# First layer of a two-layer decoder: a new order of all engines over neighbouring sequences, side chains further apart, PSUM banks dealt out anew

## The chip, the cores and the metric

The kernel runs on 1 core of one Trainium2 chip. The metric is the device time of one execution in microseconds, lower is better.

## What is computed

32 sequences of 128 tokens with 128 features go through two layers. Only the first three blocks of the first layer matter here; each is added to its input and normalised:

```
x = _layernorm(x + _L0_attn_ref(x, ...))          # 16 heads of 64, softmax, projection, own layer norm
x = _layernorm(x + _L0_xattn_ref(x, ctx_768, ...))
x = _layernorm(x + _L0_ffn_ref(x, ...))           # 8 experts, best 2, capacity 256
# cross block: v = x @ Wv.T + bv ; t = ctx @ Wt.T + bt
# out[i, j] = (v_i . t_j) / max(|v_i| |t_j|, 1e-8)
# expert block: probs = softmax(x @ Wg), top_k(2), place in the expert's list by a running count
```

The second layer has another attention, another cross block and another mixture of experts; the change doesn't touch it.

## The kernel before, in words

All data are float32. The first layer's attention, cross block and routing form one stage, worked sequence by sequence. Five instruction queues are written by hand: TensorE (PE), VectorE (DVE), ScalarE (ACT), GpSimd (POOL) and SyncE, which loads x and ctx. Each engine has a function `a_half(h)` that lists the steps of one **half step**; h(0) is the sequence whose attention is in its middle, h(1) the one after it, h(-1), h(-2) the ones before. So a half step holds steps of six sequences at different ages, and what an engine does is in order: a step that waits holds up all steps behind it on that engine. `Skewed.run` issues half steps -2 and up as straight code, then a loop over pairs, then the last half steps as straight code; its last argument says how far behind the oldest step is.

The steps, by the names used below:

- **Main path of one sequence**: x is turned (bank `xT`); q and k are projected for two head chunks at a time (`qk0` to `qk3`, `a_qk`, L1853); scores of 8 heads in two banks (`S00`, `S01`, then `S10`, `S11`, `a_scores`, L1883); DVE takes their maxima (`a_maxima`, L1120), ACT the exponentials with row sums (`a_exps`, L871), DVE the inverse sums (`a_inverse`, L1129), POOL multiplies (`a_normalise_probs`, L649, four per sequence, called norm00, norm01, norm10, norm11 here); PE turns the probabilities (`P00` to `P11`, `a_p_turn`), ACT copies `P00` and `P10` out of PSUM, DVE `P01` and `P11` (`a_p_copy`, L1103); PE multiplies with v (`v0`, `v1`, `O0`, `O1`, `a_outputs`, L1900) and projects (`Y`, `a_project`, L1907).
- **Normalisations**: DVE takes y out of `Y` with statistics (`a_project`, L1148), POOL the reciprocal root (`a_rsqrt`, FRONT), DVE `y_norm`; POOL MIDDLE; DVE `x1_norm` (L1114) gives x1.
- **Cross block**: x1 is turned (`x1T`), projected (`vT`, `x1_side`), then dot products with the text side (`D`, `dots`, L1922 and L1923); norms (`x1_norm2` on DVE, `x1_norm_of_v` on POOL), `cosine_norms` (L1171 and the reciprocal L1173), `cosines` (L1178, L1181, statistics); POOL BACK; DVE `x2_norm`; POOL keeps x2 (`a_keep`). The text side is `cT`, `tT`, `tn`, `tnr` (`a_ctx_turn`, `ctx_side`, `ctx_norm2`, `ctx_norm_row`).
- **Routing**: `x2T`, logits (`L`, `a_route`), `a_choose` in 13 small DVE steps with one exponential on ACT (`route_exp`), counts (`C`, `places`), five `a_list_rows` steps on DVE, and `a_spread_rows` on POOL: a copy and two indirect DMAs (L661, L666, L668).

PSUM has eight banks. `A_ORDER` is the order in which PE fills them in a half step, as (bank, name, how many sequences ahead). PE waits until the bank's use before it has been drained (`fill`), and for the banks whose copies it reads.

Of the kernel before, what the change touches and what calls it, by code (L numbers as in the profile page):

```python
# [11 lines left out]
B, T, D = 32, 128, 128  # L12
# [20 lines left out]
CHOOSING, PLACING = 9, 5  # L33
SOFTMAX = 4
# [147 lines left out]
def build(nc, x, ctx_768, L0_attn_w_q, L0_attn_w_k, L0_attn_w_v, L0_attn_w_proj, L0_attn_b_proj,  # L182
# [6 lines left out]
    with ExitStack() as ctx:  # L189
# [98 lines left out]
        def raw_qk(s, n):  # L288
# [127 lines left out]


        SETUP = BankUse([0] * BANKS, ["wvT", "wtT", "b1T"], 1)
        A_ORDER = [(4, "O1", -1), (0, "xT", 1), (2, "tT", 0), (5, "cT", 1), (0, "qk0", 1),
# [4 lines left out]
        AQ = Skewed(SETUP.after, A_ORDER, 2, -4)  # L424

        F0_ORDER = ["T0", "T1"]
        for e in range(E):
# [151 lines left out]
        def _(pool):  # L579
# [57 lines left out]
            def ctx_norm(s):  # L637
                taken(pool, AQ, "tn", s)
                nc.gpsimd.tensor_tensor(t_norm[:, 0:1], t_norm2[:, 0:1], half[:, 0:1], ALU.pow).then_inc(t_norm_ready, 1)

            def x1_norm_of_v(s):
                pool.wait_ge(v_norm2_ready, s.times(1, 1))
                nc.gpsimd.tensor_tensor(v_norm[:, 0:1], v_norm2[:, 0:1], half[:, 0:1], ALU.pow).then_inc(v_norm_ready, 1)

            def a_normalise_probs(s, g, par):

                pool.wait_ge(inv_sum_ready[g], s.times(2, par + 1))
                heads = probs[:, g, par * 4:par * 4 + 4, 0:T]
                nc.gpsimd.tensor_tensor(heads, heads, inv_sum[:, g, par * 4:par * 4 + 4].unsqueeze(2).broadcast_to([128, 4, T]),  # L649
                                        ALU.mult).then_inc(normed_probs_ready[g], 1)  # L650

            def a_keep(s):
                pool.wait_ge(x2_ready, s.times(1, 1))
                nc.gpsimd.tensor_tensor(X[:, s.times(1), :], x2[:, s.parity, :], ones[:], ALU.mult).then_inc(x2_kept, 1)

            def a_spread_rows(s):

                pool.wait_ge(x2_kept, s.times(1, 1))
                if s.start >= UNROLL:
                    pool.wait_ge(rows_spread[s.parity], s.halved(32))  # L660
# [14 lines left out]
            def a_half(h):  # L675
                a_biases(h(0))
                a_normalise_probs(h(0), 0, 0)
                a_rsqrt(h(-2), BACK)
                a_normalise_probs(h(0), 0, 1)
                a_rsqrt(h(-1), FRONT)  # L680
                a_keep(h(-2))
                a_normalise_probs(h(0), 1, 0)
                a_rsqrt(h(-1), MIDDLE)
                a_normalise_probs(h(0), 1, 1)
                ctx_norm(h(0))
                x1_norm_of_v(h(-1))
                a_spread_rows(h(-4))

            AQ.run(pool, a_half)

# [131 lines left out]
        def _(act):  # L822
# [52 lines left out]
            def a_x_turned(s):  # L875
                copy(AQ, "xT", s, xT[:, s.parity * T:(s.parity + 1) * T], lambda b: b[:, 0:T])

            def a_ctx_turned(s):
                copy(AQ, "cT", s, cT[:, 0:T], lambda b: b[0:CD, 0:T])
# [47 lines left out]
            def a_half(h):  # L927
                a_qk_copy(h(0), 2)
                a_x_turned(h(1))
                ctx_side(h(0))  # L930
                route_exp(h(-3))
                a_exps(h(0), 0, 0)
                a_ctx_turned(h(1))
                a_exps(h(0), 0, 1)
                a_qk_copy(h(1), 0)
                a_v_copy(h(0))
                a_exps(h(0), 1, 0)
                a_p_copy(h(0), 0)
                a_exps(h(0), 1, 1)
                a_qk_copy(h(1), 3)  # L940
                ctx_norm_row(h(-1))
                a_qk_copy(h(1), 1)
                x2_turned(h(-2))
                a_o_copy(h(0))
                x1_turned(h(-1))
                x1_side(h(-1))
                a_p_copy(h(0), 1)

            act.wait_ge(c_weights, 16 * 8)
            AQ.run(act, a_half)  # L950
# [149 lines left out]
        def _(dve):  # L1100
# [161 lines left out]

            def a_half(h):
                a_maxima(h(0), 0, 0)
                a_choose(h(-3), 0)
                a_maxima(h(0), 0, 1)
                a_choose(h(-3), 1)
                a_o_copy(h(-1))
                cosine_norms(h(-2))
                a_choose(h(-3), 2)  # L1270
                a_inverse(h(0), 0, 0)
                cosines(h(-2))
                a_choose(h(-3), 3)
                a_maxima(h(0), 1, 0)
                a_choose(h(-3), 4)
                a_inverse(h(0), 0, 1)
                a_maxima(h(0), 1, 1)
                a_choose(h(-3), 5)
                a_project(h(-1))
                a_choose(h(-3), 6)  # L1280
                x2_norm(h(-2))
                a_choose(h(-3), 7)
                a_choose(h(-3), 8)
                a_list_rows(h(-4), 0)
                a_inverse(h(0), 1, 0)
                a_choose(h(-3), 9)
                a_list_rows(h(-4), 1)
                a_p_copy(h(0), 0)
                y_norm(h(-1))
                a_choose(h(-3), 10)  # L1290
                a_inverse(h(0), 1, 1)
                a_list_rows(h(-4), 2)
                x1_norm(h(-1))
                a_choose(h(-3), 11)
                a_list_rows(h(-4), 3)
                a_choose(h(-3), 12)
                a_v_copy(h(0))
                ctx_norm2(h(0))
                a_p_copy(h(0), 1)
                a_list_rows(h(-4), 4)  # L1300
                x1_norm2(h(-1))
                a_route_logits(h(-2))
                ctx_norm_columns(h(0))


# [513 lines left out]
        def _(pe):  # L1819
# [127 lines left out]
            places = staged(places)  # L1947

            def a_half(h):
                a_outputs(h(-1), 1)  # L1950
                a_x_turn(h(1))
                ctx_side(h(0))
                a_ctx_turn(h(1))
                a_qk(h(1), 0)
                a_scores(h(0), 1)
                a_project(h(-1))
                a_v(h(0), 0)
                places(h(-4), AQ, a_chosen, SOFTMAX + CHOOSING)
                a_qk(h(1), 2)
                a_p_turn(h(0), 0, 0)  # L1960
                a_p_turn(h(0), 0, 1)
                a_qk(h(1), 3)
                ctx_norm_row(h(-1))
                a_qk(h(1), 1)
                x2_turn(h(-2))
                a_outputs(h(0), 0)
                x1_turn(h(-1))
                a_v(h(0), 1)
                x1_side(h(-1))
                ctx_norm2(h(0))  # L1970
                a_p_turn(h(0), 1, 0)
                a_p_turn(h(0), 1, 1)
                dots(h(-1))
                a_route(h(-2))
                a_scores(h(1), 0)

            AQ.run(pe, a_half)

# [312 lines left out]
```

## Time and profile before

| | us |
|---|---|
| median of 3 runs | 2075.62 (2075.02 to 2076.31) |
| the profiled execution's own time | 2071.83 |
| span of its profile | 2070.0 |

| engine | busy us, whole span |
|---|---|
| PE (matmuls) | 1666.8 |
| PEld (weight loads) | 1265.3 |
| DVE | 1555.1 |
| ACT | 1242.7 |
| POOL | 1197.4 |

Busy time is the sum of an engine's instructions. It doesn't say which engine bounds the stage: the queues are in order, so the idle time ahead of an instruction and what ended it have to be read from the timeline. PEld is the weight load that runs beside PE. In a timeline a row's duration may overlap the start of the next row, so the distance of two starts is the better price of a step. The stage that the change touches ends at about 690 us; the expert block and the second layer come after it.

### The profile page before, as it was taken

The numbers are of one execution on the slowest core, as the hardware profiler recorded it, in microseconds if no ns is written. First come the engines' busy times: TensorE is split into PE (matmuls) and PEld (weight loads), VectorE is DVE, ScalarE is ACT, GpSimd is POOL, SyncE is SP. The second block draws the span as 40 slices with busy tenths as digits, with TensorE's granted clock in tenths as the row PEclk, the third lists the DMA queues.
The fourth block names the chain that finished last, engine by engine and source line by source line (L and its number), as shares of the span: only waits on it lengthen the run. The fifth ranks groups of instructions, "written<-read, shape, count | busy, mean of one in ns | idle before, by whom it ended". The sixth has DMA issues, their size and how long they took to land.

```text
span 2070.0 us, 47661 instructions
## 1 busy us (share of the span) xinstructions
PE 1666.8 (81%) x13589; PEld 1265.3 (61%) x13590; DVE 1555.1 (75%) x4805; ACT 1242.7 (60%) x4663; POOL 1197.4 (58%) x1953
## 2 busy tenths in 40 slices
PE   3988988988987477888888888888888888588880
PEld 2777777777775455565665665666655666456660
DVE  1677777777776336888988888888889888566667
ACT  2666666666664236777777777777777777322220
POOL 2455655556554246666767667667667664246661
PEclk9999999999998678999999999999999999589995
DMA  6200000000000123000000000000000000011114
GB/s 193 59 11 13 14 12 12 14 10 14 15 11 8 49 54 107 9 15 10 15 14 8 14 13 10 14 12 11 14 9 15 14 6 7 21 40 50 48 45 123
DMA packets 76611, 58.51 MB, mean 28 GB/s; under 512 B 20928, under 2 KB 68192, under 8 KB 76256
## 3 DMA queue, kind: packets, MB, share of 16 engines
q1 hardware_dynamic: 55280, 33.11, 5.7%
q0 software_dynamic: 8448, 17.35, 3.7%
q10 hardware_dynamic: 12784, 6.94, 1.1%
q8 instruction: 36, 0.59, 0.1%
q14 instruction: 63, 0.52, 0.1%
HBM read 35.83 MB, written 19.44 MB: 27 GB/s over the span
## 4 chain that ended last, share of the span: by engine, by line
POOL 18%; issue 16%; PE 13%; DVE 11%; ACT 2%; DMA 1%; POOLq 0%; DVEq 0%; ACTq 0%; SPq 0%
POOL r_norm L719 7%; PE bank L1822 4%; PE bank L2231 3%; PE bank L2243 3%; POOL probs L733 3%; POOL lists L759 2%; DVE norm L1420 2%; POOL picked L711 2%; DVE x L1389 2%; ACT probs L976 2%; DVE probs L1472 1%; POOL d_rstd L699 1%; PE bank L2043 1%; POOL null_p L739 1%; POOL staged_x L748 1%
## 5 line engine op out<-in xcount | busy, mean ns | idle before, releaser
L976 ACT ACTIVATE probs<-probs,neg_top 128x130 f32<-128x130 f32 (+1 forms) x1024 | 397.8, 396 | 36.9 <-DVE neg_top L1480 28.1
L1822 PE MATMUL bank<-ident,probs 128*128 128x128 f32 x1624 | 270.5, 298 | 106.2 <-DVE probs L1472 32.0
L1822 PEld LDWEIGHTS bank<-ident,probs 128*128 128x128 f32 x1624 | 204.4, 155 | 201.5 <-issue 80.4
L719 POOL TENSOR_TENSOR r_norm<-norm,minus_half 128x16 f32<-128x16 f32 x64 | 188.4, 2944 | 109.2 <-DVE norm L1426 106.0
L1103 DVE COPY pT<-bank 128x512 f32<-128x512 f32 (+2 forms) x272 | 155.3, 571 | 118.9 <-PE bank L1822 118.0
L976 ACT ACTIVATION_READ_ACCUMULATOR probs<-probs,neg_top 128x1 f32 x1024 | 198.3, 194 | 0.0
L871 ACT ACTIVATE probs<-bank,neg_top 128x128 f32<-128x128 f32 x512 | 179.7, 370 | 0.0
L2043 PE MATMUL bank<-d_wkv,xT 128*128 128x512 f32 x256 | 161.3, 717 | 17.3 <-ACT xT L859 17.3
L859 ACT ACTIVATE pT<-bank 128x512 f32<-128x512 f32 x192 | 114.7, 597 | 82.5 <-PE bank L1822 82.3
L649 POOL TENSOR_TENSOR probs<-probs,inv_sum 128x512 f32<-128x512 f32 x128 | 133.1, 1040 | 41.7 <-DVE inv_sum L1129 40.8
L733 POOL TENSOR_TENSOR probs<-probs,inv_sum 128x512 f32<-128x512 f32 x128 | 131.6, 1049 | 22.8 <-DVE inv_sum L1505 22.8
L1079 ACT ACTIVATE o<-o 128x512 f32<-128x512 f32 x72 | 45.4, 630 | 150.7 <-DVE o L1731 150.7
L1120 DVE TENSOR_REDUCE neg_top<-bank 128x4 f32<-128x512 f32 x128 | 86.6, 679 | 50.2 <-PE bank L1883 50.0
L1103 DVE COPY oT<-bank 128x512 f32<-128x512 f32 x136 | 93.1, 684 | 33.6 <-PE bank L1822 30.7
L1853 PE MATMUL bank<-xT,a_wq 128*128 128x128 f32 x512 | 106.6, 291 | 13.9 <-DVE pT L1103 12.2
L871 ACT ACTIVATION_READ_ACCUMULATOR probs<-bank,neg_top 128x1 f32 x512 | 108.6, 212 | 0.0
L1853 PE MATMUL bank<-xT,a_wk 128*128 128x128 f32 x512 | 101.0, 280 | 0.0
L1822 PE MATMUL bank<-ident,x 128*128 128x128 f32 x128 | 43.1, 337 | 70.6 <-DVE x L1114 44.5
L757 POOL TENSOR_TENSOR pool_waits<-ones 1x1 f32<-1x1 f32 x32 | 6.1, 191 | 153.5 <-DVE list_to L1585 153.5
L1853 PEld LDWEIGHTS bank<-xT,a_wq 128*128 128x128 f32 x512 | 79.5, 195 | 21.4 <-issue 17.8
L859 ACT ACTIVATE qkT<-bank 128x512 f32<-128x512 f32 x130 | 78.4, 606 | 20.4 <-PE bank L1853 20.2
L1420 DVE TENSOR_REDUCE norm<-oT 128x8 f32<-128x512 f32 x128 | 86.5, 678 | 5.3 <-ACT oT L1000 5.3
(344 smaller groups left out, 5055.8 us busy)
## 6 DMA issues: line engine op xcount, KB each, us to landing
f_w<-in_L_ffn_W SPq DMA_DIRECT2D x32, 256.0 KB, 5.5
probs<-lists SPq DMA_DIRECT2D x72, 64.5 KB, 1.8
f_w<-results_of ACTq DMA_DIRECT2D x16, 256.0 KB, 3.8
ctx_in<-in_ctx SPq DMA_DIRECT2D x64, 48.0 KB, 1.7
xin<-in_x SPq DMA_DIRECT2D x32, 64.0 KB
rows_in<-t_b SPq DMA_DIRECT2D x1, 2048.0 KB, 12.4
xin<-X SPq DMA_DIRECT2D x32, 64.0 KB
t_b<-in_L_ffn_b SPq DMA_DIRECT2D x1, 2048.0 KB, 10.3
```

The lines of the kernel that those rows point to most:

```text
L649: nc.gpsimd.tensor_tensor(heads, heads, inv_sum[:, g, par * 4:par * 4 + 4].unsqueeze(2).broadcast_to([128, 4, T]), ALU.mult).then_inc(norm ...
L719: nc.gpsimd.tensor_tensor(r_norm[:, at], norm2[:, at], minus_half[:, at], ALU.pow).then_inc(r_norm_ready[w], 1)
L733: nc.gpsimd.tensor_tensor(heads, heads, inv_sum[:, g, par * 4:par * 4 + 4].unsqueeze(2).broadcast_to([128, 4, T]), ALU.mult).then_inc(norm ...
L859: drained(use, name, nc.scalar.activation(out, src(b), func, **kw))
L871: done = nc.scalar.activation(probs[:, g, k, 0:T], b[:, j * T:(j + 1) * T], ACT.Exp, bias=neg_top[:, g, k:k + 1], accum_out=row_sum[:, g, ...
L976: done = nc.scalar.activation(probs[:, unit % 2, k, first:], sims[:, unit % 2, k, first:], ACT.Exp, bias=neg_top[:, unit, k:k + 1], accum_ ...
L1103: drained(use, name, nc.vector.tensor_copy(out, src(b)))
L1120: nc.vector.tensor_reduce(neg_top[:, g, par * 4:par * 4 + 4], b[:, :].rearrange("p (j k) -> p j k", j=4), AX.X, ALU.max, negate=True).then ...
L1420: nc.vector.tensor_reduce(norm2[:, n * UNIT:(n + 1) * UNIT], squares[n % 2].rearrange("p (h d) -> p h d", d=HD), AX.X, ALU.add).then_inc(d ...
L1822: return nc.tensor.transpose(out, src, ident[0:k, 0:k])
L1853: done = nc.tensor.matmul(b[:, (2 * c + k) * T:(2 * c + k + 1) * T], w[:, (2 * n + c) * 128:(2 * n + c + 1) * 128], xT[:, s.parity * T:(s. ...
L2043: filled(DQ, f"{w}{half}", nc.tensor.matmul(b[:, :], srcT[:, s.parity * T:(s.parity + 1) * T], weights[:, at + half * BANK:at + (half + 1) ...
```

## The change

Only the order of steps in the first layer's five `a_half` functions and `A_ORDER` are changed; the steps themselves are the same. The oldest step is now five sequences behind and not four, so the stage has 39 half steps instead of 38.

```diff
-        A_ORDER = [(4, "O1", -1), (0, "xT", 1), (2, "tT", 0), (5, "cT", 1), (0, "qk0", 1),
...
-                   (5, "P11", 0), (3, "D", -1), (7, "L", -2), (6, "S00", 1), (1, "S01", 1)]
-        AQ = Skewed(SETUP.after, A_ORDER, 2, -4)
+        A_ORDER = [(0, "xT", 1), (4, "O1", -1), (2, "vT", -2), (0, "qk0", 1), (4, "S10", 0), (2, "S11", 0),
+                   (3, "D", -2), (7, "Y", -1), (1, "cT", 0), (5, "v0", 0), (1, "tT", 0), (6, "C", -5), (7, "qk2", 1),
...
+                   (3, "x2T", -2)]
+        AQ = Skewed(SETUP.after, A_ORDER, 2, -5)
             def a_half(h):
                 a_biases(h(0))
                 a_normalise_probs(h(0), 0, 0)
-                a_rsqrt(h(-2), BACK)
+                x1_norm_of_v(h(-2))
                 a_normalise_probs(h(0), 0, 1)
                 a_rsqrt(h(-1), FRONT)
-                a_keep(h(-2))
                 a_normalise_probs(h(0), 1, 0)
                 a_rsqrt(h(-1), MIDDLE)
                 a_normalise_probs(h(0), 1, 1)
+                a_rsqrt(h(-2), BACK)
+                a_keep(h(-2))
                 ctx_norm(h(0))
-                x1_norm_of_v(h(-1))
-                a_spread_rows(h(-4))
+                a_spread_rows(h(-5))
```

On ACT `route_exp(h(-4))` and the copies of `vT` (`x1_side(h(-2))`) now stand ahead of the first exponentials; the copies of `qk0`, `cT` and `tT` stand later. The three engines that the prediction speaks of:

**TensorE, the end of a half step.** Before: from the turn of x2 (`ident,x`) and `O0` to the first scores of the next sequence; the second `ident,x` is the turn of x1.

```order
L1822 MATMUL bank<-ident,x 128x128
L1900 MATMUL bank<-pT,v 64x128 x8
L1822 MATMUL bank<-ident,x 128x128
L1859 MATMUL bank<-a_wv,xT 128x512
L1917 MATMUL bank<-x1T,c_wvT 64x128
L1869 MATMUL bank<-ones,tT 128x1
L1822 MATMUL bank<-ident,probs 128x128 x8
L1922 MATMUL bank<-tT,vT 128x128
L1923 MATMUL bank<-ones,vT 128x1
L1932 MATMUL bank<-c_wg,x2T 128x8
L1883 MATMUL bank<-qkT 128x128 x8
L1900 MATMUL bank<-pT,v 64x128 x8
```

Now, from `v1` to the `vT` of the next half step; the first `ident,x` is the turn of x1, the second that of x2:

```order
L1859 MATMUL bank<-a_wv,xT 128x512
L1869 MATMUL bank<-ones,tT 128x1
L1822 MATMUL bank<-ident,probs 128x128 x8
L1822 MATMUL bank<-ident,x 128x128
L1932 MATMUL bank<-c_wg,x2T 128x8
L1883 MATMUL bank<-qkT 128x128 x8
L1822 MATMUL bank<-ident,x 128x128
L1822 MATMUL bank<-ident,xin 128x128
L1900 MATMUL bank<-pT,v 64x128 x8
L1917 MATMUL bank<-x1T,c_wvT 64x128
```

The turn of x1 moved from ahead of `v1` to behind the turns of the probabilities, and `vT`, which reads it, moved into the next half step; `D` follows there behind the scores.

**VectorE, the steps that lead to the copy of `P01` (`pT<-bank`).** Before, from the first list rows:

```order
L1241 SCALAR_TENSOR_TENSOR place<-bank,next_row 128x8
L1242 TENSOR_TENSOR place<-bank,next_row 128x8
L1243 TENSOR_TENSOR next_row<-next_row,bank 128x8
L1244 TENSOR_TENSOR next_row<-next_row,bank 128x8
L1129 RECIPROCAL inv_sum<-row_sum 128x4
L1203 TENSOR_REDUCE best_two<-rest 128x1
L1247 TENSOR_TENSOR place<-place,hot 128x16
L1103 COPY pT<-bank 128x512
L1114 TENSOR_SCALAR y<-y,d_mean_var,d_rstd 128x128
```

Now, from the third inverse sum:

```order
L1129 RECIPROCAL inv_sum<-row_sum 128x4
L1241 SCALAR_TENSOR_TENSOR place<-bank,next_row 128x8
L1242 TENSOR_TENSOR place<-bank,next_row 128x8
L1243 TENSOR_TENSOR next_row<-next_row,bank 128x8
L1244 TENSOR_TENSOR next_row<-next_row,bank 128x8
L1178 TENSOR_TENSOR cosine<-bank,cosine 128x128
L1181 TENSOR_TENSOR cosine<-cosine,x 128x128
L1107 BN_STATS d_stats<-cosine 128x6
L1108 MEMSET wait_here 1x1
L1109 BN_AGGR d_mean_var<-d_stats 128x2
L1210 SCALAR_TENSOR_TENSOR rest<-hot,score_p 128x8
L1103 COPY pT<-bank 128x512
```

The cosine steps (L1178, L1181, statistics) stood ahead of the maxima of the second score half; now they, and the two rows of `cosine_norms` a little above, stand between y's statistics (L1148) and the copy of `P01`.

**GpSimd, the end of a half step.** Before, from norm10 on:

```order
L649 TENSOR_TENSOR probs<-probs,inv_sum 128x4x128
L623 TENSOR_TENSOR d_var_eps<-d_mean_var,eps 128x1
L626 TENSOR_TENSOR d_rstd<-d_var_eps,minus_half 128x1
L649 TENSOR_TENSOR probs<-probs,inv_sum 128x4x128
L639 TENSOR_TENSOR t_norm<-t_norm,half 128x1
L643 TENSOR_TENSOR v_norm<-v_norm,half 128x1
L661 TENSOR_TENSOR staged_x<-X,ones 128x128
L666 TENSOR_TENSOR pool_waits<-ones 1x1
L668 DMA rows_in<-staged_x,list_to 65536x128 x2
```

Now, from norm11 on:

```order
L649 TENSOR_TENSOR probs<-probs,inv_sum 128x4x128
L623 TENSOR_TENSOR d_var_eps<-d_mean_var,eps 128x1
L626 TENSOR_TENSOR d_rstd<-d_var_eps,minus_half 128x1
L654 TENSOR_TENSOR X<-x,ones 128x128
L639 TENSOR_TENSOR t_norm<-t_norm,half 128x1
L661 TENSOR_TENSOR staged_x<-X,ones 128x128
L666 TENSOR_TENSOR pool_waits<-ones 1x1
L668 DMA rows_in<-staged_x,list_to 65536x128 x2
L634 TENSOR_TENSOR x_bias<-xin,a_bp 128x128
L635 TENSOR_TENSOR x_beta<-xin,a_beta 128x128
```

v's norm left this place for one behind norm00; BACK and the keeping of x2 came here, ahead of the row issue (L661 to L668) and of the next sequence's biases.

## Rows read from the trace of the kernel before

**Rows 1.** Windows, 200 to 300 us: PE, PEld, DVE, ACT, POOL busy (instructions), granted clock, DMA, GB/s.

```profile
200.00:300.00 100.00, 89.74 (x800) 73.12 (x798) 77.50 (x297) 65.38 (x266) 59.05 (x100) 1.00 0.04 12
```

**Rows 2.** Instructions of line 1148: count, duration, first and last start.

```profile
L1148 DVE TENSOR_TENSOR y<-bank,x_bias x32: 277/278/292, 63.4 to 664.1; 128x128 f32<-128x128 f32 x32
```

**Rows 3.** TensorE's timeline, one sequence: start us, us, instruction, idle before and releaser.

```profile
424.74 1.09 PE L1900 MATMUL bank<-pT,v 128*64 128x128 f32 x16
...
426.03 0.43 PE L1864 MATMUL bank<-cT,c_wtT 96*64 96x128 f32 x2
...
426.54 0.41 PE L1853 MATMUL bank<-xT,a_wq 128*128 128x128 f32 x2
...
427.55 1.16 PE L1883 MATMUL bank<-qkT 64*128 64x128 f32 x16
428.64 2.05 PE L1907 MATMUL bank<-a_wp,oT 128*128 128x128 f32 x16
...
433.06 1.09 PE L1822 MATMUL bank<-ident,probs 128*128 128x128 f32 x8 [0.17 <-DVE y L1148]
...
435.73 0.46 PE L1853 MATMUL bank<-xT,a_wq 128*128 128x128 f32 x2 [0.46 <-DVE pT L1103]
...
436.89 1.09 PE L1900 MATMUL bank<-pT,v 128*64 128x128 f32 x16
439.27 0.33 PE L1822 MATMUL bank<-ident,x 128*128 128x128 f32 x1 [1.28 <-DVE x L1114]
439.44 1.04 PE L1859 MATMUL bank<-a_wv,xT 128*128 128x512 f32 x2
...
442.10 0.48 PE L1922 MATMUL bank<-tT,vT 64*128 64x128 f32 x2
...
442.63 0.39 PE L1932 MATMUL bank<-c_wg,x2T 128*128 128x8 f32 x2
...
444.05 1.09 PE L1900 MATMUL bank<-pT,v 128*64 128x128 f32 x16
```

**Rows 4.** VectorE's timeline, the same sequence.

```profile
427.10 0.95 DVE L1173 RECIPROCAL cosine<-cosine 128x128 f32<-128x128 f32 x1
...
429.20 1.05 DVE L1181 TENSOR_TENSOR cosine<-cosine,x 128x128 f32<-128x128 f32 x1
...
430.72 0.20 DVE L1230 TENSOR_SCALAR score_p<-score_exp,first_of 128x8 f32<-128x8 f32 x1
...
432.73 0.28 DVE L1148 TENSOR_TENSOR y<-bank,x_bias 128x128 f32<-128x128 f32 x1
...
433.51 0.34 DVE L1114 TENSOR_SCALAR x<-cosine,d_mean_var,d_rstd 128x128 f32<-128x128 f32 x1
...
434.11 0.16 DVE L1241 SCALAR_TENSOR_TENSOR place<-bank,next_row 128x8 f32<-128x8 f32 x1
...
434.40 0.17 DVE L1129 RECIPROCAL inv_sum<-row_sum 128x4 f32<-128x4 f32 x1
...
434.90 0.68 DVE L1103 COPY pT<-bank 128x512 f32<-128x512 f32 x1
...
438.24 0.98 DVE L1114 TENSOR_SCALAR x<-y,d_mean_var,d_rstd 128x128 f32<-128x128 f32 x1 [0.75 <-POOL d_rstd L626]
```

**Rows 5.** GpSimd's timeline, the same sequence.

```profile
423.81 0.55 POOL L643 TENSOR_TENSOR v_norm<-v_norm,half 128x1 f32<-128x1 f32 x1 [1.15 <-DVE v_norm L1165]
...
427.97 0.47 POOL L634 TENSOR_TENSOR x_bias<-xin,a_bp 128x128 f32<-128x128 f32 x1
...
429.06 1.04 POOL L649 TENSOR_TENSOR probs<-probs,inv_sum 128x512 f32<-128x512 f32 x1 [0.23 <-DVE inv_sum L1129]
...
438.09 1.04 POOL L649 TENSOR_TENSOR probs<-probs,inv_sum 128x512 f32<-128x512 f32 x1
```

**Rows 6.** VectorE's timeline, the last list row of the stage.

```profile
686.23 0.16 DVE L1258 CAST list_to<-row_now 128x2 uint32<-128x2 f32 x1
```

**Rows 7.** GpSimd's timeline, the last row issue of the stage.

```profile
690.16 0.99 POOL L668 DMA_INDIRECT rows_in<-staged_x,list_to  x1 [0.30 <-issue]
```

More of the change, by code:

```diff
@@ L929, in a_half @@
                 a_x_turned(h(1))
+                route_exp(h(-4))
+                x1_side(h(-2))
+                a_exps(h(0), 0, 0)
+                a_exps(h(0), 0, 1)
+                a_ctx_turned(h(0))
+                a_exps(h(0), 1, 0)
+                a_v_copy(h(0))
                 ctx_side(h(0))
[L931 to L934, printed above, removed]
+                a_exps(h(0), 1, 1)
+                a_p_copy(h(0), 0)
                 a_qk_copy(h(1), 0)
[L936 to L939, printed above, removed]
                 a_qk_copy(h(1), 3)
                 ctx_norm_row(h(-1))
+                a_o_copy(h(0))
                 a_qk_copy(h(1), 1)
+                a_p_copy(h(0), 1)
+                x1_turned(h(-1))
                 x2_turned(h(-2))
[L944 to L947, printed above, removed]
             act.wait_ge(c_weights, 16 * 8)
@@ L1264, in a_half @@
                 a_maxima(h(0), 0, 0)
-                a_choose(h(-3), 0)
+                a_choose(h(-4), 0)
                 a_maxima(h(0), 0, 1)
-                a_choose(h(-3), 1)
+                a_choose(h(-4), 1)
                 a_o_copy(h(-1))
+                a_maxima(h(0), 1, 0)
+                a_choose(h(-4), 2)
+                a_inverse(h(0), 0, 0)
+                a_maxima(h(0), 1, 1)
+                a_choose(h(-4), 3)
+                x1_norm2(h(-2))
+                a_choose(h(-4), 4)
@@ L1269, in a_half @@
+                a_inverse(h(0), 0, 1)
+                a_choose(h(-4), 5)
+                a_project(h(-1))
+                a_choose(h(-4), 6)
                 cosine_norms(h(-2))
-                a_choose(h(-3), 2)
-                a_inverse(h(0), 0, 0)
+                a_choose(h(-4), 7)
+                a_inverse(h(0), 1, 0)
+                a_list_rows(h(-5), 0)
                 cosines(h(-2))
-                a_choose(h(-3), 3)
-                a_maxima(h(0), 1, 0)
-                a_choose(h(-3), 4)
@@ L1276, in a_half @@
[L1276 to L1287, printed above, removed]
+                a_choose(h(-4), 8)
                 a_p_copy(h(0), 0)
@@ L1289, in a_half @@
                 y_norm(h(-1))
-                a_choose(h(-3), 10)
+                a_list_rows(h(-5), 1)
+                a_choose(h(-4), 9)
                 a_inverse(h(0), 1, 1)
-                a_list_rows(h(-4), 2)
+                a_list_rows(h(-5), 2)
                 x1_norm(h(-1))
-                a_choose(h(-3), 11)
-                a_list_rows(h(-4), 3)
-                a_choose(h(-3), 12)
+                a_choose(h(-4), 10)
+                a_list_rows(h(-5), 3)
+                a_choose(h(-4), 11)
@@ L1297, in a_half @@
+                a_list_rows(h(-5), 4)
+                a_choose(h(-4), 12)
                 a_v_copy(h(0))
+                x2_norm(h(-2))
                 ctx_norm2(h(0))
                 a_p_copy(h(0), 1)
-                a_list_rows(h(-4), 4)
-                x1_norm2(h(-1))
-                a_route_logits(h(-2))
+                a_route_logits(h(-3))
                 ctx_norm_columns(h(0))
@@ L1949, in a_half @@
             def a_half(h):
+                a_x_turn(h(1))
                 a_outputs(h(-1), 1)
-                a_x_turn(h(1))
-                ctx_side(h(0))
-                a_ctx_turn(h(1))
+                x1_side(h(-2))
                 a_qk(h(1), 0)
                 a_scores(h(0), 1)
+                dots(h(-2))
                 a_project(h(-1))
+                a_ctx_turn(h(0))
                 a_v(h(0), 0)
-                places(h(-4), AQ, a_chosen, SOFTMAX + CHOOSING)
+                ctx_side(h(0))
+                places(h(-5), AQ, a_chosen, SOFTMAX + CHOOSING)
                 a_qk(h(1), 2)
@@ L1963, in a_half @@
                 ctx_norm_row(h(-1))
+                a_outputs(h(0), 0)
                 a_qk(h(1), 1)
-                x2_turn(h(-2))
-                a_outputs(h(0), 0)
-                x1_turn(h(-1))
                 a_v(h(0), 1)
-                x1_side(h(-1))
                 ctx_norm2(h(0))
@@ L1972, in a_half @@
                 a_p_turn(h(0), 1, 1)
-                dots(h(-1))
-                a_route(h(-2))
+                x1_turn(h(-1))
+                a_route(h(-3))
                 a_scores(h(1), 0)
+                x2_turn(h(-2))
             AQ.run(pe, a_half)
```

5 rows, old and new, of the table A_ORDER are left out of this document.

## The prediction

> **What bounds the kernel now.** I read the windows first, for the stage that the change touches: TensorE's matmuls fill 89.7 of 100 us at the full granted clock (1.00, 2.4 GHz), VectorE 77.5, ScalarE 65.4, GpSimd 59.1 [rows 1]. So TensorE is nearest to its limit, and no engine is full. Next the rhythm: y is taken out of its bank 32 times, first at 63.4 and last at 664.1 us, 600.7 us for 31 distances [rows 2]. In the middle a half step lasts 444.05 - 424.74 = 19.31 us [rows 3]. Then TensorE's timeline for where its tenth is lost: 1.28 us ahead of the turn of x1, which waits for VectorE's x1; 0.46 ahead of `qk1`, which waits until VectorE has copied `P01` out of bank 1; 0.17 ahead of `P00`, which waits for y to leave bank 7 [rows 3]. Together 1.91, so TensorE's own work is 17.4 us a half step; its rows overlap by up to 0.1 at each such start, which makes 17.1 at the least. None of the three is a lack of speed of VectorE: its queue is in order, and what TensorE waits for stands behind other work.
>
> Last, VectorE beside GpSimd. The same operation of line 1114 takes 0.34 us alone and 0.98 when it starts at 438.24, beside the normalisation that GpSimd started at 438.09 and ends at 439.13; the sum of cosine and x1 takes 1.05 beside the one of 429.06, and ends 0.15 after it [rows 4, 5]. A VectorE operation that works from SBUF to SBUF stands still while GpSimd normalises. A copy out of PSUM does not: 0.68 at 434.90. So a price on VectorE depends on what GpSimd does at that moment, and a new order changes prices.
>
> **The change part by part.** No instruction is added to or taken from a sequence; what changes is who waits. The three waits above go: the turn of x1 now comes after the turns of the probabilities, some 4 us later in the half step; `qk1` has bank 3, drained early by the cosine; `P00` follows `v0` in bank 5, whose copy on ScalarE ends before TensorE arrives. In exchange the cosine, which stood ahead of y, now stands between y and the copy of `P01`. `O0` waits for that copy, and all of TensorE's queue waits behind `O0`. This is the late step now, and I follow the chain once round, from the start of `S1`, the second scores:
>
> - TensorE to y: `S1` 1.09 (427.55 to 428.64), `D`, newly in between, 0.53 (442.10 to 442.63), `Y` 2.05 [rows 3]. y starts at 3.7.
> - y with its statistics 0.78 (432.73 to 433.51) [rows 4]: 4.5.
> - The first cosine operation works from SBUF to SBUF and meets a normalisation. norm00 can't start before 2.1 (the scores end at 1.16, a maximum over a bank is as long as the bank's copy, 0.68, an inverse sum 0.17), v's root of 0.55 stands behind it, and then norm01, each 1.04 [rows 4, 5]: norm01 runs from about 3.9 to 4.95 and holds the cosine to 5.0. Its reciprocal 0.95 [rows 4]: 6.0.
> - One choice step and the third inverse sum, 0.3 (their like, at 430.72 and 434.40, take 0.20 and 0.17 and overlap); four list rows 0.29 (434.11 to 434.40); cosine out of the bank 0.3, as y at 432.73 [rows 4]: 6.9. The inverse sum has released norm10, 6.5 to 7.55, which holds the sum with x1 to 7.7, by the 0.15 seen above. Statistics 0.47 (0.78 less y's 0.3), a choice step 0.1, the copy of `P01` 0.68: 9.0.
> - TensorE starts 0.15 after such a copy (434.90 + 0.68, then 435.73) [rows 3, 4]: `O0` at 9.1.
> - TensorE back to the next `S1`: `O0` 1.09; `qk1` and one turn 1.16 (435.73 to 436.89); the other turn 0.17 (439.27 to 439.44); `v1`, `tn`, `P10`, `P11`, `L`, `S0` and `vT` 4.61 (439.44 to 444.05) less `D` 0.53; `O1` and the turn of x 1.29 (424.74 to 426.03); `qk0` 1.01 [rows 3]. Sum 8.8.
>
> One round is 17.9 us, with 0.5 to 0.8 of idle TensorE ahead of `O0`. By the same count three other waits come within 0.3 us of binding: `P11` behind norm11, the scores of the next sequence behind the copy of `v1`, and `S11` behind ScalarE's copies of `vT`, which stand behind the choice's exponential. So there is no cover left beyond 17.9, and a VectorE that is later by 0.3 lengthens all at once.
>
> The two holds are the unknown of this round. Below: neither happens, the round falls to 17.1, where TensorE's own work is the limit. Above: each lasts a whole normalisation, 0.5 more for the first and 0.3 more for the second: 18.7. I take 17.9, since the rows show holds that last to the end of the normalisation and no further.
>
> One more operation decides how long the first hold is: the 128x8 scaling of the expert scores, 0.20 alone [rows 4], which in the new order falls into norm00; no row shows that pairing. Held to norm00's end it delays the second inverse sum and norm01 as counted above; not held, norm01 would end some 0.25 earlier and the round would take 17.65. I count it as held, since line 1114, also a scale by a scalar, was held. The Trainium skill, SBUF — State Buffer, "Who interferes with whom", says that the form of operation (a scale by a scalar) can take both ports, and that whichever of VectorE and GpSimd starts second then waits until the other is through. By that rule the round is 17.9; by the plain row 17.65, 8 us less in the whole.
>
> **GpSimd's queue.** Behind norm11 stand now BACK, the keeping of x2, t's root, then the row issue and the biases. x2 leaves VectorE at about 13.7 after `S1` (`P01` 9.0, y's normalisation 1.4, x1 held to norm11's end at 12.2, choice steps 0.5, the copy of `v1` 0.6, x2 0.34); keeping 0.47, as long as a bias; the root and the row issue 4.16 (423.81 to 427.97); two biases of 0.47 [rows 5]: norm00 is free to start at 19.3, that is 1.4 after the next `S1`, and it's wanted at 2.1. Covered. If it were later, v's root could still slip to 4.4, another 0.7.
>
> **The end of the stage.** One more half step. For the last sequence a row issue, 3.6 (4.16 less the root's 0.55) [rows 5], now stands ahead of v's root on GpSimd, and the 13 choice steps of sequence 30, about 0.2 each [rows 4], stand ahead of the logits of sequence 31 on VectorE, 2.6. Before, both ran beside other work. I add 6.2, an estimate between 0 (all beside the chain from the last y at 664.1 to the last list row at 686.23 and the last row issue at 690.16) and 10 [rows 2, 6, 7].
>
> **Sum.** 31 distances shorter by 19.3 - 17.9 = 1.4 are 43.4; less 6.2 are 37.2. The profiled execution took 2071.8 (span 2070.0 and 1.8 around it) and would take 2034.6; the median of the runs shown is 3.8 above it, so I forecast 2075.6 - 37.2 = 2038.4, rounded 2038. What a measurement of this kernel can tell from no change is about 0.2%, 4 us.
>
> **The rivals.**
> - TensorE back to back: the holds stay away and `O0` doesn't wait. For it: only 0.5 to 0.8 are to be won. 17.1 a round, 68 less 6: 2014. Chance 0.10.
> - VectorE's whole queue becomes the bound: it is 77.5% busy with holds that a new order may make longer, and the loop from `S1` over the rest of VectorE's half step, the choice's exponential and the copies of `vT` back to `S1` ends only 0.3 before the other. With both holds at their upper bound 18.7: 19 less 6: 2063. Chance 0.11.
> - The waits only move: `O0` takes back what the three waits gave, and a round of 19.05 to 19.25 leaves no change, 2074 to 2080. Chance 0.04. Against it: the copy of `P01` would have to end 1.3 later than counted.
> - Slower, through GpSimd's queue: the row issue now stands behind the keeping of x2, which waits for the latest part of VectorE's half step; the next sequence's four normalisations and v's root wait behind it. It costs nothing until norm00 is 1.4 later than counted, and from there the round grows one for one; a round of 19.3 is reached at 2.8 late. At 2.9 the round is 19.4: 3 and 6 more, 2085. For it: two indirect DMAs whose time on GpSimd isn't fixed. Against: the loop over this queue, from x2 to norm00 5.6, norm00 and v's root 1.6, from the cosine at 4.5 to x2 9.2, is 16.4 of 17.9. Chance 0.06.
>
> **How the numbers follow.** The forecast, a round between 17.6 and 18.4, has 0.69. Faster by over 0.2% are the forecast and the first two rivals, 0.90; within 0.2% the third, 0.04; slower the fourth, 0.06. The range leaves out the last two and the far ends of the first two: 2016 (a round of 17.2) to 2060 (18.6).
>
> **What would show it.** Right: PE has no wait for x1 ahead of its turn, one ahead of `O0` of 0.5 to 1 us that ends with VectorE's copy of `P01`; a half step of 17.9; line 1181 still near 0.8 to 1.0; GpSimd idle ahead of norm00; the last row issue about 37 us earlier than 690. Wrong: `S1` or `P11` as the late step, a half step above 18.7, or GpSimd without idle time ahead of norm00.

## The result, and the profile after

The changed kernel took 2029.76 us in the median of 4 runs (2028.40 to 2032.56), the kernel before beside it 2075.97 (2075.02 to 2077.12): a ratio of 0.9779, 95% interval 0.9762 to 0.9796, 46 us faster. The profiled execution of the changed kernel took 2032.56 us with a span of 2030.8; that of before 2071.83 with 2070.0. So the two profiles differ by 39.3 us, and the medians by 7 more: before's profile lies 4 under its median, this one 3 over its own. What follows is read from the profiles.

Windows of the changed kernel, with the columns of [rows 1]:

```profile
200.00:300.00 100.00, 94.12 (x869) 78.43 (x868) 80.96 (x318) 67.97 (x286) 64.31 (x109) 1.00 0.05 15
```

Every engine is denser, TensorE 94.1 where it had 89.7. y leaves its bank 32 times (line 1148: count, duration, first and last start), to be set beside [rows 2]:

```profile
L1148 DVE TENSOR_TENSOR y<-bank,x_bias x32: 291/291/293, 60.7 to 619.3; 128x128 f32<-128x128 f32 x32
```

558.6 us for 31 distances, 42 less than before. TensorE's timeline from one `S1` to the next, where [rows 3] stood:

```profile
402.36 1.16 PE L1883 MATMUL bank<-qkT 64*128 64x128 f32 x16 [0.55 <-ACT vT L910]
...
411.17 1.09 PE L1900 MATMUL bank<-pT,v 128*64 128x128 f32 x16 [0.50 <-DVE pT L1103]
...
415.38 0.27 PE L1822 MATMUL bank<-ident,x 128*128 128x128 f32 x1
...
420.19 1.05 PE L1883 MATMUL bank<-qkT 64*128 64x128 f32 x14 [0.54 <-ACT vT L910]
```

A half step is 420.19 - 402.36 = 17.83 us. The turn of x1 (415.38) no longer waits. Two waits are left: 0.50 ahead of `O0` for the copy of `P01`, as forecast, and 0.55 ahead of `S1`, behind ScalarE's copies of `vT`. Over the middle of the stage (100 to 580 us: total us, times, longest) they stand first among TensorE's waits:

```profile
PE bank L1883 <- ACT vT L910: 12.6, 25, 0.6
PE bank L1900 <- DVE pT L1103: 11.1, 22, 0.5
```

What the copies of `vT` wait for is seen on ScalarE and VectorE:

```profile
401.32 0.30 ACT L922 ACTIVATE score_exp<-logits,score_top 128x8 f32 x1 [0.96 <-DVE score_top L1225]
...
401.62 0.35 ACT L909 ACTIVATE vT<-bank,c_bv 64x128 f32<-64x128 f32 x1
401.87 0.35 ACT L910 ACTIVATE vT<-bank,c_bv 64x128 f32<-64x128 f32 x1
```

```profile
401.04 0.14 DVE L1225 TENSOR_SCALAR score_top<-first_of 128x1 f32<-128x1 f32 x1
...
403.52 0.69 DVE L1120 TENSOR_REDUCE neg_top<-bank 128x4 f32<-128x512 f32 x1 [1.75 <-PE bank L1883]
...
404.85 0.65 DVE L1230 TENSOR_SCALAR score_p<-score_exp,first_of 128x8 f32<-128x8 f32 x1
...
405.92 0.29 DVE L1148 TENSOR_TENSOR y<-bank,x_bias 128x128 f32<-128x128 f32 x1
406.24 0.29 DVE L1107 BATCH_NORM_STATS2 d_stats<-y 128x6 f32<-128x128 f32 x1
...
406.72 0.59 DVE L1171 TENSOR_SCALAR cosine<-t_norm_row,v_norm 128x128 f32<-128x128 f32 x1
...
409.15 0.77 DVE L1181 TENSOR_TENSOR cosine<-cosine,x 128x128 f32<-128x128 f32 x1
...
410.43 0.68 DVE L1103 COPY pT<-bank 128x512 f32<-128x512 f32 x1
...
417.19 0.47 DVE L1142 TENSOR_SCALAR t_norm_l<-ones,t_norm 128x128 f32<-128x128 f32 x1 [0.45 <-POOL t_norm L639]
...
418.86 0.14 DVE L1225 TENSOR_SCALAR score_top<-first_of 128x1 f32<-128x1 f32 x1
```

ScalarE stood 0.96 us in `route_exp` for VectorE's second choice step (line 1225), with the copies of `vT` queued behind it. That step comes at the end of VectorE's half step, and near its start VectorE itself had waited 1.75 for the scores of `S1` (line 1120). So there is a loop from `S1` over VectorE's whole queue, the exponential and the copies of `vT` back to `S1`. In it VectorE waits 0.45 for t's root, which on GpSimd stands behind the keeping of x2 (line 654):

```profile
404.44 1.04 POOL L649 TENSOR_TENSOR probs<-probs,inv_sum 128x512 f32<-128x512 f32 x1 [0.61 <-DVE inv_sum L1129]
...
406.20 1.03 POOL L649 TENSOR_TENSOR probs<-probs,inv_sum 128x512 f32<-128x512 f32 x1
...
408.73 1.04 POOL L649 TENSOR_TENSOR probs<-probs,inv_sum 128x512 f32<-128x512 f32 x1 [0.73 <-DVE inv_sum L1129]
...
416.19 0.46 POOL L654 TENSOR_TENSOR X<-x,ones 128x128 f32 x1 [0.94 <-DVE x L1114]
416.60 0.55 POOL L639 TENSOR_TENSOR t_norm<-t_norm,half 128x1 f32<-128x1 f32 x1
```

Three VectorE operations on the forecast's chain end with a normalisation: score_p at 405.50 with norm00 (405.48), line 1171 at 407.31 with norm01 (407.23), line 1181 at 409.92 with norm10 (409.77). (x1's line 1114 is held by norm11 to 0.98, as before.) Not every operation that works from SBUF to SBUF is held: y's statistics started at 406.24, inside norm01, and took 0.29, as they do elsewhere. In the kernel before, a step of 128x8 had been held in the same way (line 1205, to 432.80, by its norm01, 431.74 to 432.78; 0.20 alone):

```profile
432.15 0.65 DVE L1205 SCALAR_TENSOR_TENSOR masked<-score_p,best_two,expert 128x8 f32<-128x8 f32 x1
```

One loss stands at the start of the stage. SyncE's queue and TensorE:

```profile
45.14 0.33 SPq L495 DMA_DIRECT2D ctx_in<-in_ctx  x1
...
72.86 1.93 SPq L490 DMA_DIRECT2D xin<-in_x  x1
```

```profile
78.61 0.48 PE L1822 MATMUL bank<-ident,xin 128*128 128x128 f32 x1 [7.73 <-DMA xin<-in_x]
```

```profile
75.00:80.00 5.00, 1.39 (x11) 1.17 (x13) 0.00 (x0) 0.28 (x1) 0.00 (x0) 0.50 0.39 48
80.00:85.00 5.00, 5.00 (x34) 4.45 (x32) 0.69 (x1) 3.38 (x18) 0.00 (x0) 0.50 0.00 0
```

In the half step of sequence 0 SyncE loads ctx of sequence 2 into the buffer of sequence 0, and waits for that sequence's turn (`cT`) to have read it. The change puts this turn a half step later, so the load went out at 45.14, and behind it in the queue the mixture's weights, the clearing of its lists, and x of sequence 3 (72.86); in the kernel before the same two loads went out at 34.95 and 61.72:

```profile
34.95 0.43 SPq L495 DMA_DIRECT2D ctx_in<-in_ctx  x1
...
61.72 1.35 SPq L490 DMA_DIRECT2D xin<-in_x  x1
```

TensorE stood 7.73 us for that x, and after the idle stretch ran at half the clock (granted 0.50, 1.2 GHz) from 75 to 85 us. The second y comes 27.07 us after the first, before 18.79.

At the end the last list row of VectorE and the last row issue of GpSimd, beside [rows 6] and [rows 7]:

```profile
645.65 0.22 DVE L1258 CAST list_to<-row_now 128x2 uint32<-128x2 f32 x1
```

```profile
649.27 0.95 POOL L668 DMA_INDIRECT rows_in<-staged_x,list_to  x1 [0.30 <-issue]
```

The last row issue comes 30.0 us after the last y, before 26.1. So the 39.3 us of the profiles are: the first y 2.7 earlier; the first distance +8.3; the other 30 distances -50.5 (531.5 against 581.9; 3.1 of it is one half step of 22.42 us that before lost at a granted clock of 0.51 from 380 to 387 us, which the changed kernel did not have); the end of the stage +3.9; the rest of the kernel +1.7.

### The profile page after: what moved, and what is told of

Read it like the earlier page. It is cut to its first block, busy times and chain, and to the rows that moved or that the text cites. A ratio compares the mean times of both kernels' runs of the same rounds, so it can differ in the third digit from the quotient of the medians.

```text
span 2030.8 us, 47737 instructions
## 1 busy us (share of the span) xinstructions
PE 1646.7 (81%) x13589; PEld 1257.3 (62%) x13590; DVE 1540.7 (76%) x4805; ACT 1236.0 (61%) x4663; POOL 1193.3 (59%) x1953
## 4 chain that ended last, share of the span: by engine, by line
POOL 18%; issue 17%; PE 14%; DVE 11%; ACT 2%; DMA 1%; POOLq 0%; DVEq 0%; ACTq 0%; SPq 0%
POOL r_norm L719 8%; PE bank L1822 4%; PE bank L2231 3%; PE bank L2243 3%; POOL probs L733 3%; DVE norm L1420 2%; POOL picked L711 2%; POOL lists L759 2%; DVE x L1389 2%; DVE probs L1472 1%; ACT probs L976 1%; PE bank L2043 1%; POOL d_rstd L699 1%; POOL null_p L739 1%; POOL staged_x L748 1%
## 5 line engine op out<-in xcount | busy, mean ns | idle before, releaser
L2043 PE MATMUL bank<-d_wkv,xT 128*128 128x512 f32 x256 | 162.1, 720 | 17.3 <-ACT xT L859 17.3
L1883 PE MATMUL bank<-qkT 64*128 64x128 f32 x1024 | 75.2, 286 | 15.8 <-ACT vT L910 14.2
L859 ACT ACTIVATE qkT<-bank 128x512 f32<-128x512 f32 x130 | 74.3, 606 | 21.6 <-PE bank L1853 19.6
```

What stands on the lines that cost most here:

```text
L859: drained(use, name, nc.scalar.activation(out, src(b), func, **kw))
L2043: filled(DQ, f"{w}{half}", nc.tensor.matmul(b[:, :], srcT[:, s.parity * T:(s.parity + 1) * T], weights[:, at + half * BANK:at + (half + 1) ...
```

## The experiments

Two questions were open: which loop sets 17.83, and what the start cost. A loop here is a chain of steps and waits that comes back to the same instruction one half step later; the half step can't be shorter than the longest of them. Theory A: two loops lie close together. The one over VectorE's whole half step, its second choice step, the exponential, the copies of `vT` and `S1` binds at 17.83; the one that was forecast, from the cosine over the copy of `P01`, `O0` and TensorE back to `S1`, would by itself be 8.81 + 8.48 = 17.3, measured from `S1` to `O0` and, without the wait ahead of `S1`, from `O0` to `S1`. Theory B: the loop over `P01` binds as forecast, and the wait ahead of `S1` only follows it. Each run is compared with the kernel before on its own chip, so the ratios are what compares. Half steps are the distance of two `S1` in the middle of the stage.

| kernel | median us | ratio to before [95%] | half step us |
|---|---|---|---|
| the change | 2029.76 | 0.9779 [0.9762, 0.9796] | 17.83 |
| e1_vt_first | 2014.46 | 0.9726 [0.9698, 0.9755] | 17.33 |
| e3_tnorm_first | 2014.17 | 0.9719 [0.9691, 0.9748] | 17.37 |
| e2_cosine_late | 2035.02 | 0.9824 [0.9796, 0.9852] | 18.18 |
| e4_no_hold | 2020.52 | 0.9755 [0.9727, 0.9783] | 17.65 |
| e5_loads_ahead | 2018.84 | 0.9747 [0.9729, 0.9765] | 17.84 |
| e6_all (e1, e3, e4, e5) | 1998.70 | 0.9658 [0.9641, 0.9674] | 17.07 |
| e8_no_late_inverse (e1, e3, e5) | 2005.39 | 0.9667 [0.9650, 0.9684] | 17.25 |
| e7_v_early (e6 and v) | 1996.07 | 0.9632 [0.9614, 0.9650] | 16.95 |
| p1_x1_late (one part on before) | 2094.01 | 1.0118 [1.0097, 1.0139] | 19.2 and more |

**The copies of `vT` ahead of the exponential** (ScalarE), which cuts the loop of theory A alone.

```diff
-                route_exp(h(-4))
                 x1_side(h(-2))
+                route_exp(h(-4))
```

> The changed kernel with one swap on ScalarE: the copies of vT ahead of the choice's exponential. Theory A: the half step of 17.84 us is bound by the loop that runs from S1 once through VectorE's half step to the choice's second step, ScalarE's exponential, the copies of vT and back to S1. Then the wait of 0.55 ahead of S1 goes, the half step falls to 17.3 to 17.4, and the time falls by about 13 us to 2017. Theory B (as predicted): the loop over the copy of P01 and O0 binds alone. Then the wait ahead of S1 goes, the one ahead of O0 grows from 0.50 to about 1.0, and half step and time stay at 17.84 and 2030.

The half step fell to 17.33, and of TensorE's waits in the middle (100 to 580 us: total us, times, longest) the one for `vT` is gone:

```profile
PE bank L1900 <- DVE pT L1103: 11.1, 22, 0.5
```

Theory A holds: the wait ahead of `S1` was the binding one, and the loop over `P01`, untouched, then binds at 17.33.

**t's root ahead of the keeping of x2** (GpSimd), which shortens the same loop by VectorE's 0.45 us.

```diff
-                a_keep(h(-2))
                 ctx_norm(h(0))
+                a_keep(h(-2))
```

> The changed kernel with t's root ahead of the keeping of x2 on GpSimd. VectorE waits 0.45 us for that root at the end of each half step. Theory A (the loop over VectorE's half step binds): that wait goes, the half step falls by about 0.4 to 17.4, the time by about 11 us to 2019. Theory B (P01 and O0 alone): VectorE's wait goes and the next one, for S1, grows by as much; half step and time stay.

17.37, with the wait ahead of `O0` alone. Two edits on two engines, both on the loop of theory A, end at nearly the same half step: the untouched loop over `P01`, 17.3 by the sum above, is what is left.

**The cosine behind the copy of `P01`** (VectorE), which cuts the forecast loop.

```diff
-                cosines(h(-2))
                 a_choose(h(-4), 8)
                 a_p_copy(h(0), 0)
+                cosines(h(-2))
```

> The changed kernel with VectorE's cosines (L1178, L1181, statistics) behind the copy of P01 and not ahead of it. Theory A (the loop over VectorE's half step and vT binds): the wait ahead of O0 goes, the one ahead of S1 grows; VectorE waits some 0.7 us for the turned P01, gains the 0.48 that L1181 is held, so the half step is 17.8 to 18.1 and the time 2030 to 2037. Theory B (the loop over P01 and O0 binds alone): O0 starts about 0.6 earlier, the half step falls to 17.2 to 17.4, the time to about 2015.

TensorE's waits, 100 to 580 us:

```profile
PE bank L1883 <- ACT vT L910: 13.1, 26, 0.6
PE bank L1883 <- DVE v L1103: 9.9, 25, 0.5
```

The wait ahead of `O0` went, the one of 0.55 ahead of `S1` stayed, and the half step grew to 18.18, so theory B falls. The two new waits, 0.39 ahead of `S0` (VectorE's copy of `v1`) and 0.23 ahead of `P11` (norm11), follow the later VectorE. VectorE and GpSimd there:

```profile
429.45 0.96 DVE L1210 SCALAR_TENSOR_TENSOR rest<-hot,score_p 128x8 f32<-128x8 f32 x1
430.34 0.68 DVE L1103 COPY pT<-bank 128x512 f32<-128x512 f32 x1
...
431.25 0.29 DVE L1181 TENSOR_TENSOR cosine<-cosine,x 128x128 f32<-128x128 f32 x1
```

```profile
429.35 1.04 POOL L649 TENSOR_TENSOR probs<-probs,inv_sum 128x512 f32<-128x512 f32 x1 [0.72 <-DVE inv_sum L1129]
```

Line 1181 was free of norm10 (0.29), but the choice step that now came first took the hold: 0.96 us for 128x8, where the changed kernel had 0.13. The hold moved to another operation and became longer, 0.83 in place of 0.48; that 0.35 is what the half step grew.

**The third inverse sum behind the cosine** (VectorE), so that norm10 comes too late to hold line 1181.

```diff
-                a_inverse(h(0), 1, 0)
                 a_list_rows(h(-5), 0)
                 cosines(h(-2))
+                a_inverse(h(0), 1, 0)
```

> The changed kernel with VectorE's third inverse sum behind the cosine and not ahead of it, so that GpSimd's third normalisation starts after the sum with x1 (L1181). If L1181 is held by that normalisation, it falls from 0.77 to about 0.29 us; the copy of P01 and all behind it come 0.4 to 0.5 earlier, O0's wait falls to about 0.1, and since both loops hold these steps the half step falls to 17.4, the time to about 2018. Rival: 0.77 is the operation's own price or another one's doing; then L1181 and the half step stay, and only the third normalisation is later.

Only 17.65; the size was missed. Line 1181 is free in the first of these rows, but norm10, now started at 404.08, ends at 405.12, and y's normalisation (line 1114) takes the hold:

```profile
403.10 0.29 DVE L1181 TENSOR_TENSOR cosine<-cosine,x 128x128 f32<-128x128 f32 x1
...
403.97 0.68 DVE L1103 COPY pT<-bank 128x512 f32<-128x512 f32 x1
404.57 0.63 DVE L1114 TENSOR_SCALAR y<-y,d_mean_var,d_rstd 128x128 f32<-128x128 f32 x1
```

0.63 instead of 0.34: of the 0.48 gained 0.29 is given back, and 17.83 - 0.48 + 0.29 = 17.64. The copy of `P01` between them, out of PSUM, covers half a microsecond of the normalisation unheld (0.68). The wait ahead of `O0` went, the one ahead of `S1` stayed, again as theory A has it: the loop over VectorE's whole queue binds. The kernel before already had this hold in the same place: behind its copy of `P01` y's normalisation met norm10 (434.90 to 435.94) and took 0.53:

```profile
435.50 0.53 DVE L1114 TENSOR_SCALAR y<-y,d_mean_var,d_rstd 128x128 f32<-128x128 f32 x1
```

**The load of ctx behind the mixture's loads** (SyncE), in sequence 0's half step alone a new order.

```diff
-                load_ctx(h(2))
                 if h.reg is None and h.start == 0:
                     load_mixture(0, L0_ffn_W1, L0_ffn_W2)
...
+                load_ctx(h(2))
```

> The changed kernel with one line of SyncE moved: in half step 0 the load of ctx for sequence 2 is issued behind the expert weights and not ahead of them. Theory: in the changed kernel that load waits for cT of sequence 0, which is turned a half step later than before, so 4 MB of weights and the zero fills start at 45.5 us and not at 35.4, and x of sequence 3 lands behind them at 78.5. Then in this run the weights start near 35, TensorE's wait of 7.7 us for x goes, the distance of the first two y falls from 27.1 to about 18, and the time by about 8 us to 2022. Rival: the transfers take as long wherever they start and hold up other loads instead; then the first two y stay about 27 apart or another wait of that size appears, and the time stays at 2030.

x of sequence 3 then goes out at 62.01:

```profile
59.52 2.44 SPq L495 DMA_DIRECT2D ctx_in<-in_ctx  x1
62.01 0.49 SPq L490 DMA_DIRECT2D xin<-in_x  x1
```

The first distance of y falls from 27.07 to 16.28, so the late load had cost 10.8 us in the changed kernel's profile: 7.7 of waiting, and the half clock fits the other 3; the granted clock is 1.00 in each 5 us from 60 to 85. It is not always as much: e1 to e4 keep the late load, and their first distances are 24.50 to 24.71 with waits of 5.6 to 6.4 for that x, so there it costs 8.2 to 8.4. By the medians e5 gains 0.0032 of the ratio, some 7 us, and the two intervals just touch. The distances in the middle are the same to 0.02. The last distance is 2.1 us shorter too (15.59 for 17.73), but that isn't the load's doing: e1 to e4, which keep it, have 15.4 to 15.9 there. In the changed kernel's profile the clock was down at that place:

```profile
615.00:620.00 5.00, 5.00 (x24) 4.99 (x24) 1.13 (x7) 0.00 (x0) 1.41 (x2) 0.50 0.08 26
```

In e5 it was 1.00 up to 610 us, past its last y at 606.1.

**All four that gained, and without the late inverse sum.**

> The changed kernel with vT's copies first, t's root first, the third inverse sum late and the weights' loads ahead, all four. If both loops bind and the late loads cost 8 us: the half step falls to 17.0 to 17.3, where TensorE's own work is the limit, and the time to 2000 to 2008. If one loop alone bound (P01 and O0), only the inverse sum and the loads count: 17.4 and about 2010.

> e6_all without its part on the third inverse sum: the copies of vT ahead of the choice's exponential, t's root ahead of the keeping of x2, and the loads of ctx ahead. Theory: the hold of the sum of cosine and x1 (line 1181, 0.77 us) then binds alone, through the copy of P01 and TensorE's wait of 0.5 us ahead of O0: half step 17.3 to 17.4 as with either of the first two parts alone, 31 times 0.27 = 8 us more than e6_all, 2005 to 2008. Rival: with both of the other waits gone the wait ahead of O0 is no limit of its own, half step 17.1 and about 1999.

e6 ran a half step in 17.07, with one wait of TensorE left that repeats:

```profile
PE bank L1883 <- DVE v L1103: 8.5, 27, 0.4
```

e8 kept the hold of line 1181 (its median is 0.77 us again), the wait ahead of `O0`, and 17.25:

```profile
PE bank L1900 <- DVE pT L1103: 11.0, 22, 0.5
```

So the late inverse sum is worth 0.18 a half step once the other loop no longer covers it, less than the 0.27 expected. Between the first and the last y the profiles differ by 7.3 us (532.6 in e8, 525.3 in e6), but 1.9 of that is the last distance (17.21 against 15.36), where e8's clock was down (0.61 from 580 to 585 us); the other 5.4 are 30 times 0.18. The ratios of the two, taken on two chips, overlap.

**VectorE's copy of `v1` behind x1's normalisation**, ahead of choice steps and list rows, on top of e6.

```diff
                 x1_norm(h(-1))
+                a_v_copy(h(0))
                 a_choose(h(-4), 10)
...
-                a_v_copy(h(0))
                 x2_norm(h(-2))
```

> The four changes of e6_all together, and VectorE copies the second half of v right behind x1's normalisation, ahead of choice steps and list rows. Theory: in e6_all the only wait left on TensorE is 0.31 us ahead of the next sequence's first scores, for that copy; it ends some 0.6 us earlier now, the wait goes and TensorE runs back to back: half step 17.07 less 0.31 = 16.76, 31 times 0.31 = 9.6 us less than e6_all, about 1989. Rival: the choice steps and list rows that now stand behind the copy put off what follows on VectorE (the logits, the maxima of the next sequence), another wait takes its place, and it stays at 17.0 to 17.1 and 1998.

```profile
200.00:300.00 100.00, 99.60 (x906) 82.90 (x904) 84.51 (x338) 72.31 (x304) 66.81 (x114) 1.00 0.05 15
```

TensorE is busy for 99.6 of 100 us, so it is nearly the limit now. The half step is 16.95 in the mean (16.85 to 17.04), 0.19 more than the 16.76 expected. The wait ahead of `S0` is gone and `S0` starts 0.22 after the logits in place of 0.59, but the turns of x2 and of x behind it now take 0.28 and 0.26 to the next start, or a little more, in place of 0.17 and 0.20, in delays too short to show as waits. So the rival that another wait takes its place was partly right. The gain over e6 is smaller than the 9.6 us expected: 0.12 a half step, 3.7 us between the first and the last y, 0.0026 of the ratio. At 0.9632 of before it has the lowest ratio of this study, though its interval overlaps that of e6.

**One part of the change alone.** On the kernel before, the turn of x1 and its projection stand behind the turns of the probabilities, on ScalarE their copies behind the copy of `P10`; all else stays.

```diff
-                   (4, "O0", 0), (6, "x1T", -1), (7, "v1", 0), (2, "vT", -1), (3, "tn", 0), (4, "P10", 0),
-                   (5, "P11", 0), (3, "D", -1), (7, "L", -2), (6, "S00", 1), (1, "S01", 1)]
+                   (4, "O0", 0), (7, "v1", 0), (3, "tn", 0), (4, "P10", 0),
+                   (5, "P11", 0), (6, "x1T", -1), (2, "vT", -1), (3, "D", -1), (7, "L", -2), (6, "S00", 1), (1, "S01", 1)]
```

> The kernel before with one part of the change alone: x1's turn and the projection to vT behind v1, tn and the turns of P10 and P11, just ahead of D, on TensorE and ScalarE; nothing moves to another half step. Theory: the chain x1T, copy, vT, copies, D is as long as the wait that is removed, so TensorE waits between these steps instead, and the half step stays between 19.1 and 19.4, the time at 2070 to 2078: only the further distance of the side chain takes the wait away. Rival: the wait of 1.28 is worth what its row says; then the half step falls to about 18.0 and the time to about 2036.

The wait of 1.28 for x1 is gone [rows 3], and two new ones stand in its place, since turn, projection and dot products now follow each other with nothing between (TensorE's waits, 100 to 580 us):

```profile
PE bank L1922 <- ACT vT L910: 16.9, 24, 0.7
...
PE bank L1917 <- ACT x1T L859: 8.8, 24, 0.4
```

0.70 and 0.37 are 1.07 for 1.28: where the clock was full the half step was 19.19, as expected. But it was full less often, and the kernel was slower, which no theory of mine had. Windows:

```profile
508.00:511.00 3.00, 1.93 (x14) 1.44 (x14) 1.80 (x8) 1.67 (x5) 0.55 (x1) 1.00 0.00 0
511.00:514.00 3.00, 3.00 (x34) 2.82 (x36) 1.64 (x7) 0.25 (x1) 1.64 (x4) 0.78 0.00 0
514.00:517.00 3.00, 3.00 (x20) 2.02 (x16) 2.47 (x5) 1.45 (x8) 2.40 (x4) 0.65 0.13 44
```

After a stretch in which TensorE was busy for 1.93 of 3 us the granted clock falls to 0.78 and 0.65, and half steps of 20.5 to 20.8 follow; over each 100 us from 200 to 600 it is 0.91 to 0.95, where before had 1.00 but for one stretch (0.97 from 300 to 400 us). What in the order brings the clock down so often stays open. For the study it says that moving the turn alone wins nothing, 0.1 us a half step at the full clock. In the changed kernel, which puts half a step between the turn, `vT` and `D`, no such wait is left; no run has that distance alone, so that it is what turns the wait into work is argued and not shown.

## Why the prediction held, and where it did not

- **The three waits go: right.** In the middle of the stage no row of the changed kernel has a wait ahead of the turn of x1, `qk1` or `P00`.
- **`O0` waits for the copy of `P01`: right, but not the late step.** The chain was walked correctly, each step 0.05 to 0.3 early: y at 3.56 after `S1` (3.7 forecast), line 1171 done at 4.95 (5.0), the reciprocal at 5.94 (6.0), line 1181 at 7.56 (7.7), the copy at 8.75 (9.0), `O0` at 8.81 (9.1). What was too large in the sum: the way to the end of the copy by 0.25, `O0` starts 0.06 after the copy and not 0.15, and TensorE's way back is 8.48 and not 8.8, as the rows overlap more than the forecast took off. This loop is 17.3, as e1 measured, and not 17.9. TensorE's own work was oversized too: 17.1 was to be the least, and e7 ran at 16.95.
- **Which loop binds: wrong.** The forecast counted `S11` behind ScalarE's copies of `vT` as 0.3 from binding, and named "`S1` or `P11` as the late step" as a sign against itself. `S1` is the late step, by 0.5 us. The loop of the second rival, over VectorE's whole queue, is what binds, at 17.83 and not at its upper bound of 18.7. The other near loop that it named, `S0` behind the copy of `v1`, shows as a wait in e2 and e4 (0.39 and 0.32) and is the one wait left in e6 (0.31). That the half step came out as forecast is luck: the error in one loop was made good by another loop of nearly the same length.
- **The holds: right for the operations counted, too wide as a rule.** Both cosine operations end with the normalisations they meet. Score_p, the undecided one, took 0.65 and ended with norm00, so held was the side to take. The trace of the kernel before had an operation of 128x8 in the same case, which the forecast did not use: line 1205 in the section on the result. The sentence that a VectorE operation from SBUF to SBUF stands still while GpSimd normalises is too wide: y's statistics (line 1107) run unheld inside norm01. What was held here are scalings by a scalar and operations with two inputs in SBUF. The Trainium skill, SBUF — State Buffer, "Who interferes with whom", has VectorE and GpSimd share one pair of ports and, where an operation of VectorE needs that pair, the second to come blocked until the other is through; the trace agrees, with 0.65 and 0.96 us for operations of 128x8.
- **GpSimd's queue: right.** norm00 waited 0.61 for its inverse sum, with GpSimd idle. What the forecast had not followed is t's root behind the keeping of x2, and VectorE waiting for it: 0.45 on the loop that binds (e3).
- **The start of the stage: missed.** The change moves `cT` a half step later, and the forecast looked at every queue but SyncE's, where a load waits for `cT` with the mixture's loads and the next x behind it. +8.3 us against before, and by e5 a cost of 8.2 to 10.8.
- **The end of the stage: too large.** +3.9 for +6.2, within the bounds of 0 and 10. How much of the added steps runs beside other work was not tested.
- **The sum.** The forecast had 31 distances shorter by 1.4. The 30 after the first gave 1.58 each without the clock's stretch, 47.4 us: the straight code and the early half steps run at 16.6 to 17.7, faster than the middle. The missed start took 8.3 of it. That 2038 comes so near to 2030 is in part luck: in the profiles the terms too small and too large cancel to 2 us (39.3 against 37.2), and the medians lie 7 us further apart than the profiles.

## What to carry to other kernels

Where several in-order queues are reordered, write down every loop that returns to the same instruction a half step later with its length, not only the longest wait: here two loops differed by 0.5 us, and a move that took a step off the shorter one and lengthened the longer gave a loss (e2), while either of two moves on the longer gave 0.5 (e1, e3). Follow each moved step to the queue that refills its buffer as well, the load queue too, above all where one-off work stands behind it. A hold between VectorE and GpSimd may only pass to another operation when its victim is moved (e2, e4): look which operation comes next in the queue. Copies out of PSUM and y's statistics ran unheld beside a normalisation here, so they are what to try in that place; no run tested that.

## What the hardware showed that was not expected

- A hold does not depend on the size of the operation held: 128x8 took 0.13 alone and 0.96 beside norm10 (line 1210 in e2), and ended with it (430.41 and 430.39).
- It depends on the operation: y's statistics of 128x128 took 0.29 inside norm01 in the changed kernel, and 0.29 alone.
- TensorE's granted clock fell again and again with waits of 0.70, 0.46, 0.37 and 0.17 us in a half step (p1), and stayed at 1.00 in the middle of the changed kernel with two of 0.50 and 0.55, and of before with waits of 1.28, 0.46 and 0.17, but for one stretch. The sum of idle time does not tell them apart; the cause was not found.
